# A mixture-of-experts and attention block: the expert gate reads raw tokens instead of normalised ones

## The chip, the cores and the metric

The kernel runs on one core of a Trainium2 chip. The metric is device time in microseconds (us), from the first to the last instruction of the core; lower is better. All tensors of the interface are float32.

## What is computed

The input x holds 16 sequences of 256 tokens of 128 numbers, so 4096 tokens. `LN` is a plain layer norm (eps 1e-5) without weights. Three layers follow each other:

```
x = x + 0.5 * ffn(LN(x))          # first expert layer
x = x + attention(LN(x))          # 16 heads of 8, causal, with relative positions
x = x + 0.5 * ffn(LN(x))          # second expert layer

ffn(xf):                           # xf: the normalised tokens, 4096 x 128
    scores = softmax(xf @ gate_w.T)            # 8 experts
    each expert takes its 512 tokens of highest score (top_k over all tokens)
    y = LN(xf[taken]) * ln_w + ln_b
    out = gelu(y @ fc1[e].T + b1[e]) @ fc2[e].T + b2[e]
    xf[taken] += out * score
    return xf
```

Note that in an expert layer the tokens are normalised twice: once by the outer `LN`, and the taken ones again inside.

## The kernel before

The 4096 tokens lie as 32 tiles of 128 tokens x 128 features in SBUF (`x_sb`). Each engine has its own hand-written instruction stream (`@block.sync`, `.gpsimd`, `.scalar`, `.tensor`, `.vector`), and every order between engines is a semaphore wait written out by hand; there is no planner. An engine works through its own stream strictly in order, so a wait holds up everything written after it.

An expert layer runs in these stages. (1) VectorE takes row statistics with `bn_stats` and `bn_aggr` (L1150, L1155), eight tiles at a time. The square root is ScalarE's (`root`, L673), the inverse deviation is refined on VectorE (L1167 to L1171, `inverse_deviations`). (2) The normalised tokens `xn` are written half by VectorE (L1186), half by ScalarE (L698). (3) TensorE transposes `xn`, four tiles to a PSUM bank (L882, two banks in turn), ScalarE copies the bank to `xnT` (L711), and TensorE computes the gate: for each tile the transposed tokens are the stationary weights and the 8 columns of `gwT` are streamed (L873). The transposition of block k stands before the gate of block k-1, so that a copy has time. (4) VectorE takes the row maximum and subtracts it (L1228, L1229), ScalarE takes the exponential (L716), VectorE sums and scales (L1233 to L1235, which releases `s_scored`). (5) A binary search of 30 steps between VectorE and TensorE (L1252 to L1258, L896) finds each expert's threshold; then token indices are worked out (L909 to L922, L1295, L1300). (6) In parallel to the search, ScalarE writes the twice-normalised tokens from `xn` to `zt` (L720) and the residual into `x_sb` (L724); SyncE stores `zt` as `table` (L410) and `x_sb` (L412). (7) GpSimd gathers rows of the table by index (L567) and adds results back (L578) while TensorE transposes weights and rows (L944, L952) and multiplies (L961, L971). The first gather needs the table stored and the first indices; TensorE needs `fc1`/`fc2` (L407, L408) before L944.

In layer one, the parameters come first: TensorE transposes them into banks 0 and 1 (L851 to L857) before any token, ScalarE copies them out (L678 to L688), and GpSimd splits the relative-position table into bf16 parts (`parts_of_pek`, L543 to L552). SyncE's stream waits for those parts (L415, `s_ext`), issues 12 small loads of them (L421), and only behind these the expert weights of layer one (L407, L408) and, behind those, the table store.

In layer two, the end of attention feeds stage 1: VectorE normalises the attention output (L1455, L1459), TensorE projects it (L1128, eight blocks of four tiles), VectorE adds it to `x_sb` (L1465) and takes the statistics of the next layer (`next_statistics`) and normalises (`next_layer`). The eight projections all stand before the first token transposition in TensorE's stream:

```python
for k in range(NT // 4):              # L1123, TensorE, end of attention
    pe.wait_ge(s_nat, k // 2 + 1)
```

Of the kernel before, what the change touches and what calls it, by code (L numbers as in the profile page):

```python
# [30 lines left out]
def macaron_block(nc, x, wq, wk, wv, wo, pek, pev, gate_w, ln_w, ln_b, fc1s, b1s, fc2s, b2s, out):  # L31
# [22 lines left out]
    with ctx:  # L54
# [37 lines left out]
        gwT, _ = place(E)  # L92
# [9 lines left out]
        vare, s0, r0, rstd, shift = (place(NT)[0] for _ in range(5))  # L102
# [10 lines left out]
        xnT, _ = place(NT * D)  # L113
# [6 lines left out]
        xn = place(NT * D, at_xn)[0].rearrange("p (t d) -> p t d", d=D)  # L120
# [95 lines left out]
        s_xn, s_xna = sem("xn_ready"), sem("xn_ready_by_scalar")  # L216
        s_shift = sem("shifts_ready")
# [51 lines left out]
        B_GATE, B_CNT, B_IDX = 2, 3, (2, 3)  # L269
        H_B, O_B, RANK_B = (4, 5), (6, 7), (4, 5, 6, 7)  # L270
# [98 lines left out]
        def weights_read(n, k):  # L369
            return 2 + n * (NAB + NXB) + NXB + k  # L370
# [13 lines left out]
        def _(sp):  # L384
# [3 lines left out]
            sp.dma_start(logit[0:E, 0:D], gate_w).then_inc(s_par, 16)  # L388
            sp.dma_start(logit[0:E * NC, D:2 * D], b1s.rearrange("e (c p) -> (e c) p", p=P)).then_inc(s_par, 16)
# [111 lines left out]
        def _(pool):  # L501
# [38 lines left out]
            def parts_of_pek():  # L540

                pool.wait_ge(s_trf, 1)
# [124 lines left out]
        def _(act):  # L667
            roots = [0]

# [5 lines left out]
            def parameters():  # L675

                act.wait_ge(s_tr, 1)
                nc.scalar.copy(b1T, tr_bank(0)[:, 0:E * NC])  # L678
                nc.scalar.copy(gwT, tr_bank(0)[:, E * NC:E * NC + E])

                nc.scalar.copy(ext[:, P - 1:3 * P - 1], tr_bank(0)[0:HD, P:3 * P])
                nc.scalar.copy(ext[:, 0:P - 1], tr_bank(0)[0:HD, P:P + 1].to_broadcast([HD, P - 1]))
                nc.scalar.copy(ext[:, 3 * P - 1:3 * P], tr_bank(0)[0:HD, P:P + 1]).then_inc(s_trf, 1)
                act.wait_ge(s_tr, 2)

                nc.scalar.copy(wT[:, 0:2].rearrange("p w (d h) -> p w d h", h=H),
                               tr_bank(1)[:, 0:2 * D].rearrange("p (w h d) -> p w d h", w=2, h=H))
                nc.scalar.copy(wT[:, 2:4], tr_bank(1)[:, 2 * D:4 * D].rearrange("p (w d) -> p w d", w=2)  # L688
                               ).then_inc(s_trf, 1)

            def expert_layer(n):
                tr = 2 + n * TRN + (NXB if n else 0)

                def second_half_of_xn(c):
                    act.wait_ge(s_shift, 4 * n + c + 1)
                    for t in range(8 * c, 8 * c + 8):
                        if t % 4 >= 2:
                            i = nc.scalar.activation(xn[:, t, :], x_sb[:, t, :], ACT.Identity,  # L698
                                                     bias=shift[:, t:t + 1], scale=rstd[:, t:t + 1])
                            if t % 4 == 3:  # L700
                                i.then_inc(s_xna, 1)

                root(QUARTERS[0])
                root(QUARTERS[1])
                if not n:
                    parameters()
                for c in range(4):
                    second_half_of_xn(c)
                    for k in (2 * c, 2 * c + 1):
                        act.wait_ge(s_tr, tr + k + 1)  # L710
                        nc.scalar.copy(xnT[:, 512 * k:512 * k + 512], tr_bank(tr + k)).then_inc(s_trf, 1)  # L711
                    if c < 2:
                        root(QUARTERS[c + 2])
# [424 lines left out]
        def _(dve):  # L1138
# [201 lines left out]
            def attention():  # L1340
# [151 lines left out]
                for c in range(1, 4):  # L1492
                    next_layer(c)
# [31 lines left out]
```

## Time and profile before

| what | value |
|---|---|
| median of 3 runs | 869.0 us (868.12, 869.0, 871.19) |
| profiled execution: span | 873.5 us; no other time of that execution is recorded |
| mean granted TensorE clock | 0.857 of full speed |
| busy: PE / DVE / ACT / POOL | 606.5 / 485.6 / 291.3 / 232.3 us |
| chain that ended last, by engine | PE 38%, DVE 25%, POOL 15%, issue 13%, DMA 6%, ACT 2% |

PE is TensorE's matmuls, PEld its weight loads, DVE is VectorE, ACT is ScalarE, POOL is GpSimd, SPq the DMA-issuing side of SyncE. The span is the profiled execution's; the median is of runs that were not profiled, and lies 4.5 us below it. A float32 matmul appears as two records of the same line, a transposition as one.

### The profile page before, as it was taken

The page shows a single profiled execution, that of the slowest core. Times are in us where ns is not written, and L with a number is a line of the kernel's source. Part 1 is how long each engine was busy: PE and PEld are TensorE (multiplying, and loading weights), DVE is VectorE, ACT ScalarE, POOL GpSimd, SP SyncE. Part 2 cuts the span into 40 slices and gives each one's busy share as a digit, 9 for nine tenths or more (in the row PEclk, how much of TensorE's full clock was granted, in tenths as well). Part 3 has the DMA queues.
Part 4 walks back from the last instruction along what each step waited for, and adds up shares of the span by engine and source line. Part 5 has one row for each costly group of instructions (what it writes and reads, how often), then busy time and mean ns, then how long its engine had stood idle before and what let it go on. Part 6 is the DMA issues. An engine that isn't in the chain of part 4 may idle for free.

```text
span 873.5 us, 25189 instructions
## 1 busy us (share of the span) xinstructions
PE 606.5 (69%) x10830; PEld 486.8 (56%) x10830; DVE 485.6 (56%) x1566; ACT 291.3 (33%) x487; POOL 232.3 (27%) x236
## 2 busy tenths in 40 slices
PE   3711899750674689998999889999864711899850
PEld 2700466540332578887888788888753700466540
DVE  7577422223751458586878677768779367422220
ACT  3580144350443133333333333333312580134310
POOL 5000548865344000000000000014220000558764
PEclk9999999985785669899999999999997555599985
DMA  5552123335389745556556445644462442123332
GB/s 134 179 156 60 39 27 43 45 31 109 122 222 232 144 64 99 76 95 82 97 85 101 76 96 80 113 74 103 87 139 68 154 129 70 36 29 45 44 28 21
DMA packets 104604, 79.30 MB, mean 91 GB/s; under 512 B 25753, under 2 KB 97586, under 8 KB 104370
## 3 DMA queue, kind: packets, MB, share of 16 engines
q1 hardware_dynamic: 91058, 62.78, 34.3%
q0 software_dynamic: 13440, 14.95, 11.0%
q8 instruction: 85, 1.39, 0.8%
q14 instruction: 21, 0.17, 0.1%
HBM read 50.64 MB, written 27.01 MB: 89 GB/s over the span
## 4 chain that ended last, share of the span: by engine, by line
PE 38%; DVE 25%; POOL 15%; issue 13%; DMA 6%; ACT 2%; SPq 1%; DVEq 0%; POOLq 0%; ACTq 0%
PE banks L1032 8%; DVE arena L1390 5%; PE banks L1089 5%; POOL out_dram L578 5%; POOL x_mid L578 5%; PE banks L1058 5%; PE banks L1035 4%; POOL arena L567 3%; PE banks L1099 3%; DMA key_parts<-arena 2%; PE banks L873 2%; DVE arena L1150 2%; PE banks L1050 2%; DMA x_mid<-arena 2%; PE banks L896 1%
## 5 line engine op out<-in xcount | busy, mean ns | idle before, releaser
L812 ACT ACTIVATE arena<-banks 128x1024 f32<-128x1024 f32 x96 | 98.3, 1024 | 198.5 <-PE banks L1058 198.5
L1390 DVE TRANSPOSE_TENSOR_REDUCE arena<-banks 128x32 f32<-128x1024 f32 x96 | 120.0, 1250 | 44.9 <-PE banks L1035 37.5
L1032 PE MATMUL banks<-arena 128*128 128x32 bf16 x3072 | 127.8, 194 | 15.3 <-issue 8.0
L1032 PEld LDWEIGHTS banks<-arena 128*128 128x128 bf16 x3072 | 106.9, 101 | 37.7 <-issue 33.8
L567 POOL DMA_INDIRECT arena<-table,arena x64 | 61.7, 964 | 121.2 <-DVE arena L1300 102.7
L1035 PE MATMUL banks<-arena 96*128 96x64 bf16 x1536 | 81.0, 198 | 5.0 <-issue 5.0
L627 POOL COPY arena<-arena 128x576 f32<-128x576 f32 x8 | 5.3, 667 | 290.8 <-PE banks L1089 287.3
L743 ACT ACTIVATE arena<-banks,arena 128x512 f32<-128x512 f32 x64 | 44.0, 687 | 93.4 <-PE banks L961 93.4
L1058 PE MATMUL banks<-arena 128*128 128x64 bf16 x1536 | 64.3, 197 | 3.3 <-issue 3.3
L961 PE MATMUL banks<-arena 128*128 128x512 f32 x128 | 64.2, 637 | 1.8 <-DVE arena L1332 1.8
L1035 PEld LDWEIGHTS banks<-arena 96*128 96x128 bf16 x1536 | 62.0, 101 | 5.8 <-issue 5.8
L1058 PEld LDWEIGHTS banks<-arena 128*128 128x128 bf16 x1536 | 61.4, 101 | 5.8 <-issue 4.1
L971 PE MATMUL banks<-arena 128*128 128x128 f32 x512 | 62.0, 281 | 1.6 <-ACT arena L743 1.6
L971 PEld LDWEIGHTS banks<-arena 128*128 128x128 f32 x512 | 60.6, 198 | 3.2 <-ACT arena L743 3.2
L896 PE MATMUL banks<-arena 128*128 128x1 bf16 x60 | 11.1, 186 | 66.4 <-DVE arena L1252 66.4
L1099 PE MATMUL banks<-arena 128*32 128x128 f32 x1536 | 54.0, 280 | 4.7 <-issue 4.6
L578 POOL DMA_INDIRECT out_dram<-arena x32 | 50.3, 1571 | 25.0 <-DVE arena L1320 8.7
L578 POOL DMA_INDIRECT x_mid<-arena x32 | 50.2, 1568 | 24.4 <-DVE arena L1320 8.6
L1089 PE MATMUL banks<-arena 128*9 128x128 f32 x1536 | 54.1, 282 | 3.6 <-DVE arena L1419 1.4
L1332 DVE TENSOR_SCALAR arena<-banks,arena 128x512 f32<-128x512 f32 x16 | 12.9, 809 | 68.6 <-PE banks L952 68.6
L1317 DVE TENSOR_TENSOR arena<-banks,arena 128x512 f32<-128x512 f32 x16 | 11.1, 691 | 67.4 <-PE banks L971 25.0
L896 PEld LDWEIGHTS banks<-arena 128*128 128x128 bf16 x60 | 6.2, 104 | 71.9 <-DVE arena L1252 71.9
(184 smaller groups left out, 1009.1 us busy)
## 6 DMA issues: line engine op xcount, KB each, us to landing
query_parts<-arena SPq DMA_DIRECT2D x8, 768.0 KB, 5.6
arena<-query_parts SPq DMA_DIRECT2D x16, 384.0 KB
table<-arena SPq DMA_DIRECT2D x2, 2176.0 KB, 9.4
arena<-in_L_ffn_fc2s_dram SPq DMA_DIRECT2D x4, 1024.0 KB, 10.7
arena<-query_parts SPq DMA_DIRECT2D x16, 256.0 KB
arena<-query_parts SPq DMA_DIRECT2D x32, 128.0 KB
key_parts<-arena SPq DMA_DIRECT2D x8, 384.0 KB, 6.0
arena<-query_parts SPq DMA_DIRECT2D x16, 192.0 KB
```

Of the source, the lines that this page charges most:

```text
L567: pool.indirect_dma_start(out=rows[:, s, :], out_offset=None, in_=table[n], in_offset=bass.IndirectOffsetOnAxis(ap=idx[:, s:s + 1], axis=0 ...
L578: pool.indirect_dma_start(out=total[n], out_offset=bass.IndirectOffsetOnAxis(ap=idx[:, s:s + 1], axis=0), in_=osb[:, e % 2, j, :], in_offs ...
L743: nc.scalar.activation(hT[:, e % 2, c, :], psum[:, H_B[k % 2], :], ACT.Gelu_apprx_tanh, bias=b1T[:, e * NC + c:e * NC + c + 1]).then_inc(s ...
L812: nc.scalar.activation(dst, psum[:, 2 * r:2 * r + 2, :].rearrange("p u (h n) -> p u h n", h=H), ACT.Exp, scale=HD ** -0.5).then_inc(s_prob, 1)
L961: pe.matmul(psum[:, H_B[k % 2], :], w1T[:, e, P * c:P * c + P], yT[:, e % 2, :], start=True, stop=True).then_inc(s_h, 1)
L971: last = pe.matmul(o, hT[:, e % 2, c, P * j:P * j + P], w2T[:, e, c, :], start=(c == 0), stop=(c == NC - 1))
L1032: pe.matmul(sc[:, :, 2 * a:2 * a + 2], rel_k[:, y:y + P], q_st[:, r, :, q0 + 2 * a:q0 + 2 * a + 2], start=(a == 0), stop=False, skip_group ...
L1035: last = pe.matmul(sc[:, 2 * g:2 * g + 2, :], k_two[0:96, r, g, L * b + P * kb:L * b + P * kb + P], q_two[0:96, r, g, :, q0:q0 + 32], star ...
L1058: last = pe.matmul(psum[:, 2 * (s % 3) + u, 64 * g:64 * g + 64], m_wts[:, s % 3, col:col + 1].to_broadcast([P, P]), eye2, start=False, sto ...
L1089: end = pe.matmul(psum[32 * j:32 * j + HD + 1, bank, P * u:P * u + P], v_pair[:, buffer, 2 * batch + kb, 4 * u + j, :], probs[:, blk, H * ...
L1099: end = pe.matmul(psum[32 * j:32 * j + 32, bank, P * u:P * u + P], rel_v[:, HD * x:HD * x + 32], probs[:, blk, :, q0:q0 + 4], start=(kb == ...
L1390: step(v.tensor_reduce(mp, psum[:, 2 * (s % 3):2 * (s % 3) + 2, :].rearrange("p u (h n) -> p (u h) n", n=32), AX.X, ALU.max, apply_transpo ...
```

## The change

The row statistics no longer stand before the gate. Since the layer norm subtracts a mean and scales by the inverse deviation, the gate's logits are `rstd * (x . (w - mean(w)))`: the gate's eight rows are centred once, raw `x_sb` is transposed, and the logits are scaled by `rstd` afterwards. The gate matmul now has `gwT` (8 columns padded to 32) as its stationary weights and streams 512 transposed tokens at once into partitions 32j of a bank, so logits come out by expert; four such blocks are copied by ScalarE (`by_expert`) and transposed back by four transpositions (`logits`). `xn` is gone: `zt` is written from `x_sb` with a scale and bias per row (`row_scale`, `row_bias`). The parameters' transpositions move behind the logits of layer one, `parts_of_pek` moves behind GpSimd's copy of the scores, `gate_w` is loaded from ScalarE's queue after a memset of its 32 lanes, and the projections of the attention output are mixed with the token transpositions of layer two.

```diff
@@ sync / gpsimd
-            sp.dma_start(logit[0:E, 0:D], gate_w).then_inc(s_par, 16)
-            parts_of_pek()
             def expert_layer(n):
                 pool.wait_ge(s_scored, n + 1)
                 pool.tensor_copy(zt[:, :, D:GW]...).then_inc(s_z, 1)
+                if not n:
+                    parts_of_pek()        # waits s_ptrf
@@ scalar
+            act.wait_ge(s_clear, 1)
+            nc.scalar.dma_start(hT[0:E, 1, 2, 0:D], gate_w).then_inc(s_gate, 16)
...
+                def x_turned(k):
+                    act.wait_ge(s_tr, tr + k + 1)
+                    nc.scalar.copy(xT[:, 512 * k:512 * k + 512], tr_bank(tr + k)).then_inc(s_trf, 1)
+                def logits_read(b):
+                    act.wait_ge(s_gated, 2 * n + b + 1)
+                    nc.scalar.copy(by_expert[:, b], psum[:, B_EXPERT[b], :]).then_inc(s_gread, 1)
+                if not n:
+                    gate_weights()        # copies gwT, s_gw
+                for k in range(6):
+                    x_turned(k)
+                logits_read(0)
+                root(ALL)
+                x_turned(6)
+                x_turned(7)
+                root(ALL)
+                logits_read(1)
                 if not n:
                     parameters()
-                for c in range(4):
-                    second_half_of_xn(c)
...
                 act.wait_ge(s_centred, n + 1)
                 nc.scalar.activation(logit, logit, ACT.Exp).then_inc(s_exp, 1)
...
-                    last = nc.scalar.activation(zt[:, t, 0:D], xn[:, t, :], ACT.Identity, scale=rstd[:, t:t + 1])
+                    last = nc.scalar.activation(zt[:, t, 0:D], x_sb[:, t, :], ACT.Identity,
+                                                bias=row_bias[:, t:t + 1], scale=row_scale[:, t:t + 1])
@@ tensor
+            pe.wait_ge(s_const, 1)
+            pe.wait_ge(s_centre, 1)
+            pe.transpose(psum[:, B_PAR[0], 0:32], hT[0:32, 1, 2, 0:D], ident[0:32, 0:32]).then_inc(s_gwT, 1)
...
+                def turn_x(k):
+                    if n:
+                        pe.wait_ge(s_wor, k + 1)
+                    else:
+                        pe.wait_ge(s_x[k // 2], 16)
+                    if k >= 2 or n:
+                        pe.wait_ge(s_trf, n * (NAB + NXB) + k - 1)
...
+                        last = pe.transpose(bank[:, P * c:P * c + P], x_sb[:, 4 * k + c, :], ident)
                 def gate(k):
+                    pe.wait_ge(s_trf, n * (NAB + NXB) + k + 1)
+                    j, b = k % 4, k // 4
+                    last = pe.matmul(psum[32 * j:32 * j + 32, B_EXPERT[b], :], gwT, xT[:, 512 * k:512 * k + 512],
+                                     start=True, stop=True)
+                    if j == 3:
+                        last.then_inc(s_gated, 1)
+                def logits(b):
+                    pe.wait_ge(s_gread, 2 * n + b + 1)
+                    for c in range(4):
+                        last = pe.transpose(psum[:, B_LOGIT[b], P * c:P * c + P], by_expert[:, b, P * c:P * c + P], ident)
+                    last.then_inc(s_logit, 1)
+                if n:
+                    for k in range(4):
+                        project(k)        # the loop of L1123, as a function
+                    pe.wait_ge(s_chr, value_chunks(NP, AV_LATER1))
+                else:
+                    pe.wait_ge(s_gw, 1)
                 for k in range(NXB):
+                    turn_x(k)
                     if k:
                         gate(k - 1)
+                    if n and k in (1, 3):
+                        project(k + 3)
+                        project(k + 4)
+                    if k == 5:
+                        logits(0)
+                gate(NXB - 1)
+                logits(1)
+                if not n:
+                    parameters()          # seven transpositions, s_ptr twice
@@ vector
                 if not n:
+                    v.memset(hT[0:32, 1, 2, 0:D], 0.0).then_inc(s_clear, 1)
+                    centre_gate()         # waits s_const 7 and s_gate; three small steps; s_centre
                     slot_constants()
-                    ...                   # statistics and normalise, chunk by chunk
+                    for c in range(4):
+                        tiles = range(8 * c, 8 * c + 8)
+                        step(row_statistics(x_sb, tiles, True))
+                        last = aggregates(tiles)
+                    step(last)
+                v.tensor_scalar(vare, mv[:, :, 1], EPS, None, ALU.add).then_inc(s_sqrt_in, 1)
+                inverse_deviations()
+                step(v.scalar_tensor_tensor(out=shift, in0=mv[:, :, 0], scalar=-1.0, in1=rstd, op0=ALU.mult, op1=ALU.mult))
...
+                inverse_deviations(into=row_scale)
+                step(v.tensor_tensor(row_bias, shift, row_scale, ALU.mult))
+                v.tensor_tensor(row_scale, rstd, row_scale, ALU.mult).then_inc(s_zin, 1)
+                for b in range(2):
+                    dve.wait_ge(s_logit, 2 * n + b + 1)
...
+                    last = v.tensor_tensor(lv[:, tiles]..., lg, rstd[...].to_broadcast([P, 4, 4, E]), ALU.mult)
+                step(last)
+                step(v.tensor_reduce(lmax, lv, AX.X, ALU.max))
@@ vector, end of attention
                 for c in range(1, 3):
                     next_statistics(c)
-                next_layer(0)
                 residual(3)
-                next_statistics(3)
-                for c in range(1, 4):
-                    next_layer(c)
+                step(next_statistics(3))
```

## Rows read from the trace of the kernel before

**Rows 1.** Timeline of layer one's gate: start, duration, engine, line, operation [idle before].

```profile
6.58 1.65 DVE L1150 BATCH_NORM_STATS2 arena<-arena 128x6 f32<-128x128 f32 x8
...
8.26 0.64 DVE L1155 BATCH_NORM_AGGREGATE arena<-arena 128x2 f32<-128x6 f32 x8
...
13.16 1.06 PE L857 MATMUL banks<-arena 128*128 128x128 f32 x4
...
14.52 0.38 ACT L688 COPY arena<-banks 128x256 f32<-128x256 f32 x1
...
27.14 0.58 ACT L711 COPY arena<-banks 128x512 f32<-128x512 f32 x1 [0.45 <-PE banks L882]
...
28.46 1.09 PE L882 MATMUL banks<-arena 128*128 128x128 f32 x4
...
29.35 1.72 PE L873 MATMUL banks<-arena 128*128 128x8 f32 x8
...
35.37 1.28 ACT L716 ACT_TABLE_LOAD   x1
...
37.85 0.42 DVE L1228 TENSOR_REDUCE arena<-banks 128x32 f32<-128x256 f32 x1 [5.22 <-PE banks L873]
...
38.65 0.34 DVE L1167 RECIPROCAL arena<-arena 128x32 f32<-128x32 f32 x1
...
38.77 0.42 ACT L716 ACTIVATE arena<-arena 128x256 f32<-128x256 f32 x1 [2.12 <-DVE arena L1229]
...
39.69 0.35 DVE L1171 RECIPROCAL arena<-arena 128x32 f32<-128x32 f32 x1
...
40.74 0.59 DVE L1235 TENSOR_TENSOR arena<-arena 128x256 f32<-128x256 f32 x1
```

**Rows 2.** Timeline of layer two's start: the same columns.

```profile
651.99 2.02 PE L1128 MATMUL banks<-arena 128*128 128x128 f32 x16 [1.48 <-DVE arena L1465]
...
662.51 1.23 DVE L1459 TENSOR_TENSOR arena<-arena 128x1024 f32<-128x1024 f32 x1
...
663.79 3.79 PE L1128 MATMUL banks<-arena 128*128 128x128 f32 x16 [5.33 <-DVE arena L1459]
...
670.69 1.27 DVE L1465 TENSOR_TENSOR arena<-arena,banks 128x512 f32<-128x512 f32 x2
...
696.54 0.59 DVE L1235 TENSOR_TENSOR arena<-arena 128x256 f32<-128x256 f32 x1
```

**Rows 3.** Stretches: us; PE, PEld, DVE, ACT, POOL busy; PE clock, DMA share, GB/s.

```profile
265.00:270.00 5.00, 2.04 (x2) 0.50 (x2) 0.30 (x1) 1.88 (x5) 3.28 (x3) 0.50 1.00 235
...
661.00:663.00 2.00, 0.00 (x0) 0.00 (x0) 1.97 (x5) 0.00 (x0) 0.00 (x0) 0.62 0.00 0
...
684.00:694.00 10.00, 9.61 (x46) 9.46 (x46) 1.09 (x6) 4.71 (x9) 0.00 (x0) 0.50 0.30 105
```

**Rows 4.** Timeline of two float32 matmuls of 512 columns, in attention.

```profile
255.44 1.10 PE L1003 MATMUL banks<-arena 128*128 128x512 f32 x2 [0.37 <-DVE arena L1358]
...
265.45 2.04 PE L1003 MATMUL banks<-arena 128*128 128x512 f32 x2 [2.75 <-DVE arena L1358]
```

**Rows 5.** Timeline: GpSimd's parts beside VectorE, and what SyncE issues behind them.

```profile
14.17 0.50 POOL L543 CAST arena<-arena 8x384 bf16<-8x384 f32 x1 [7.62 <-ACT arena L683]
...
16.37 0.84 DVE L1168 TENSOR_TENSOR arena<-arena 128x8 f32<-128x8 f32 x1
...
18.56 2.86 DVE L1186 TENSOR_SCALAR arena<-arena 128x128 f32<-128x128 f32 x4
...
20.18 0.90 POOL L552 TENSOR_TENSOR arena<-arena 8x383 bf16<-8x383 f32 x1
...
21.11 8.12 SPq L421 DMA_DIRECT2D arena<-arena  x12
...
33.73 6.39 SPq L408 DMA_DIRECT2D arena<-in_L_ffn_fc2s_dram  x1
```

**Rows 6.** Timeline: the first gather of layer one.

```profile
93.18 1.22 POOL L567 DMA_INDIRECT arena<-table,arena  x1 [51.17 <-DVE arena L1300]
```

More of the change, by code:

```diff
@@ L91, in macaron_block @@
         ones_row, _ = place(P)
-        gwT, _ = place(E)
+        gwT, _ = place(32)
+        gw_mean = place(1)[0]
         b1T, _ = place(E * NC)
@@ L101, in macaron_block @@
         mv = place(NT * 2)[0].rearrange("p (t s) -> p t s", s=2)
-        vare, s0, r0, rstd, shift = (place(NT)[0] for _ in range(5))
+        vare, s0, r0, rstd, shift, row_scale, row_bias = (place(NT)[0] for _ in range(7))
         x_sb, _ = place(NT * D)
@@ L675, in parameters @@
             def parameters():
[L677 to L684, printed above, removed]
+                act.wait_ge(s_ptr, 1)
@@ L704, in expert_layer @@
-                root(QUARTERS[1])
+                tr = n * TRN + (NXB if n else 0)
+                def x_turned(k):
[6 more added lines that the diff above has]
+                    gate_weights()
@@ L714, in expert_layer @@
-                root(ALL)
                 act.wait_ge(s_centred, n + 1)
@@ new lines, in _, with parameters @@
+            pe.wait_ge(s_centre, 1)
+            pe.transpose(psum[:, B_PAR[0], 0:32], hT[0:32, 1, 2, 0:D], ident[0:32, 0:32]).then_inc(s_gwT, 1)
+            def parameters():
+                pe.wait_ge(s_const, 9)
+                pe.wait_ge(s_par, 128)
+                pe.wait_ge(s_gw, 1)
+                bank = psum[:, B_PAR[0], :]
+                pe.transpose(bank[:, 0:E * NC], hT[0:E * NC, 1, 1, 0:D], ident[0:E * NC, 0:E * NC])
+                for t in range(2):
+                    last = pe.transpose(bank[0:HD, P + P * t:2 * P + P * t], hT[:, 1, 0, HD * t:HD * t + HD], ident)
+                last.then_inc(s_ptr, 1)
+                for i in range(4):
+                    last = pe.transpose(psum[:, B_PAR[1], D * i:D * i + D], hT[:, 0, i, 0:D], ident)
+                last.then_inc(s_ptr, 1)
@@ L1160, in _, with inverse_deviations @@
             roots = [0]
-            def inverse_deviations(tiles=range(NT), done=None):
+            def inverse_deviations(tiles=range(NT), into=rstd):
                 a = slice(tiles[0], tiles[-1] + 1)
@@ L1170, in inverse_deviations, with normalise, centre_gate @@
                 step(v.tensor_scalar(r0[:, a], r0[:, a], 0.5, None, ALU.mult))
[L1171 to L1177 removed]
+                step(v.reciprocal(into[:, a], r0[:, a]))
+            def normalise(src, dst, done, tiles=range(NT)):
                 inverse_deviations(tiles)
[L1179 to L1182 removed]
                 for t in tiles:
[L1184 to L1185 removed]
                     i = v.tensor_scalar(dst[:, t, 0:D], src[:, t, :], mv[:, t, 0:1], rstd[:, t:t + 1],
                                         ALU.subtract, ALU.mult)
[L1188 removed]
+                    if t % 4 == 3:
                         i.then_inc(done, 1)
+            def centre_gate():
+                dve.wait_ge(s_const, 7)
+                dve.wait_ge(s_gate, 16)
+                gate = hT[0:E, 1, 2, 0:D]
+                step(v.tensor_reduce(gw_mean[0:E], gate, AX.X, ALU.add))
+                step(v.tensor_scalar(gw_mean[0:E], gw_mean[0:E], -1.0 / D, None, ALU.mult))
+                v.tensor_scalar(gate, gate, gw_mean[0:E], None, ALU.add).then_inc(s_centre, 1)
             def slot_constants():
```

146 lines of the change are left out of this document (51 added, 95 removed).

## The prediction

> **What bounds the kernel now.** I read the chain of waits first, over both expert layers, then the timeline of each stretch on it, then the granted clock. From the first token to the exponential of a layer the chain runs through TensorE: block after block it transposes four tiles and multiplies them with the gate [rows 1], and VectorE stands idle for 5.22 us before L1228 until the last gate matmul is there. From that point to the release of the scores there are only short steps, and behind them a binary search whose every step waits for the one before. So each microsecond by which the scores (the end of L1235: 41.33 us in layer one [rows 1], 697.13 us in layer two [rows 2]) come earlier is a microsecond of the whole, as long as the table and the weights are in place when the search ends. The first gather starts at 93.18 us [rows 6], 51.85 us behind the scores. The sum below is therefore two shifts of the scores, less what is added in the search.
>
> **TensorE's price of a block.** Before: 1.09 us for four transpositions and 1.72 us for eight records of the gate, from the start at 28.46 to the end at 31.07 us 2.6 us with their overlap [rows 1], and blocks follow each other without a gap. Layer two shows the same durations at a granted clock of 0.50 [rows 3], so they are those of the lower level, 1.2 GHz; in layer one the column says 1.00 before the first change it records, and the durations say 1.2 GHz. After: the same four transpositions, about 0.96 us when they follow others, and one float32 matmul of 512 streamed columns. That matmul took 2.04 us from start to end where the clock stood at 0.50 and 1.10 us at about full clock [rows 3, 4]. Both contain a tail of some 0.25 us that overlaps with what follows, so I take 1.75 us low, 0.9 us high. A block then costs 2.7 us low and, with transpositions at about half, 1.5 us high. No row has only 32 weight columns: the upper bound is the row (128 columns), the lower bound a quarter of it, 0.45 us. I take the row, since it is the same number of streamed columns. The Trainium skill, page "TensorE: Matmul & The Clock Gate", section "Back-to-back issue gap", gives the spacing by the number of streamed columns alone; by that rule the padding buys nothing and the change pays 512 columns for what had been four loads of weights, which speaks against it at the low clock. So the gate by itself is not cheaper (1.75 against 1.5 us). The gain lies elsewhere: TensorE no longer waits for statistics, roots and normalised tiles.
>
> **Layer one.** Removed ahead of the first transposition: the parameters and one quarter's statistics and root. Added: a memset, the load of the gate on ScalarE's queue, three small VectorE steps, one transposition, one copy. Constants are there at 5.1 us; with 0.7 us of VectorE, 0.4 us of TensorE and 0.3 us of ScalarE the first token transposition starts at 6.9 us, if the gate's 4 KB have landed by 5 us. They travel beside 2 MB of tokens, of which the first quarter is in by 6.58 us [rows 1]. Bounds: nothing, or 4 us if they queue behind all of x. Then at the low clock 8 x 2.7 = 21.6, two groups of back-transpositions 2.0, and ScalarE's last copy 0.9: the logits are complete at 31.4 us. VectorE does not set this: four times (1.65 + 0.64) from 7.5 us ends at 16.7 us, the two root-and-refine chains (38.65 to 40.04, 1.4 us each [rows 1]) end while TensorE still multiplies. SyncE and the x loads cost nothing.
>
> Behind the logits stands a new wait. ScalarE's exponential sits behind `parameters()`, and the table load of 1.28 us, which ran at 35.37 us ahead of need [rows 1], comes only after those copies. TensorE needs 1.7 us for the seven transpositions (1.06 for the last four), ScalarE's last two copies end 0.9 us later, then 1.28 for the table and 0.42 for the exponential: exponential done 4.35 us after the logits, where three VectorE steps of 0.3 to 0.4 us alone would have allowed 1.9. I charge these 2.4 us fully. From its end to the scores 1.4 us. Scores at 31.4 + 4.35 + 1.4 = 37.15 us: **gain 4.2 us**. If the clock rises during the gate (at about 14 us), 5.4 blocks of 1.5 instead of 2.7 and shorter back-transpositions bring the logits to 25 us: gain 10.6 us.
>
> **The search of layer one.** GpSimd's nine instructions for the bf16 parts move from 14.17 to 21.08 us [rows 5], where VectorE had slack, to just behind the scores. In rows 5 a VectorE tensor_tensor of 0.17 us took 0.84 us and ended with GpSimd's instruction, and four tensor_scalars of together 1.1 us took 2.86. In the search two of five VectorE steps have two SBUF inputs. Five GpSimd instructions of 0.9 us have two inputs; each catches VectorE on average 0.3 us into a 0.6 us gap: 5 x 0.55 = **2.7 us lost**. Bounds: nothing (if the search gets in first each time), and 5 x 0.9 = 4.5 us. The Trainium skill, page "SBUF: State Buffer", section "Who interferes with whom", lets a VectorE instruction with two SBUF inputs block against any GpSimd instruction that reads SBUF, casts too; by that, estimated at the full 6.9 us of the parts, the total would be 4 us higher. In rows 5 the first cast at 14.17 us stands beside undisturbed statistics, which have one input, and decides nothing.
>
> **SyncE's queue in layer one.** Its stream waits for these parts, spends 8.12 us on the 12 loads [rows 5], some 10.3 us on the weights (29.8 to 40.1, the last issue being 6.39 us of it [rows 5]) and then stores the table, 9.4 us to landing on the profile's list of DMA issues. With scores at 37.1: parts at 45, loads issued at 53, weights at 64, table at about 75, residual at about 84. First gather at 37.1 + 51.85 + 2.7 = 92 us, scatters later. Cost nothing, cover 17 us.
>
> **Layer two.** The projections 4 to 7 are now interleaved. TensorE has done the first four at 654.0 us [rows 2] and can transpose at once, since the first tiles of x are complete; VectorE ends the last normalisation at 663.74 us as before [rows 2], so blocks 0 to 2 run in a gap where TensorE idled and where the clock fell (the stretch from 661 us, [rows 3]). The last two projections: 2.02 us warm, 3.79 us low [rows 2]; they start at 663.6. residual(3), before at 670.69 [rows 2], starts at 668.2, because root, refinement and normalisation no longer stand ahead. Statistics of the last eight tiles end at 671.8. ScalarE's order now bites: `x_turned(6)` stands behind `root(ALL)`, which waits for those statistics. TensorE has block 6 transposed at 669.8 but its copy ends at 672.9; gates 6 and 7, the copy and the back-transposition bring the logits to 676.3. The second refinement ends at 676.7, just later, so VectorE sets the pace: three steps to 678.2, exponential (table load hidden), scores at 680.0: **gain 17.1 us** at the high clock. If the clock falls at 665 us, logits at about 680 and gain 13 to 14 us; low throughout, 11.2 us. Nothing in table, weights or residual is late here: SyncE's weight loads start 2.5 us earlier. ScalarE's `zt` costs the same.
>
> **Sum.** Layer one at the low clock 4.2 - 2.7 = 1.5; layer two at the high clock 17.1; together 18.6 us. The profiled span is 873.5 us and becomes 855; the median of unprofiled runs is 869.0, 4.5 us below, and I carry the difference over: 869.0 - 18.5 = 850.5 us.
>
> **Rivals.** (a) The clock rises in layer one too: 10.6 - 2.7 + 17.1 = 25 us, 844 us. For it: gate matmuls stream for 1.75 of each 2.7 us, where before 22 us of transpositions and 8-column matmuls did not raise it. Against: only 32 of 128 weight columns are in use, which no row shows. Chance 0.3. (b) The clock stays or falls low in both layers: 1.5 + 11.2 to 13.5, 13 to 15 us less, 855 us. Chance 0.2; a late gate load (up to 4 us) lies on this side too, 859 us. (c) Slower: GpSimd's parts are starved by VectorE in the search, instead of the other way round. If they get room only when the search has ended (about 77 us), they end at 84; SyncE's 8.1 us of loads, 10.3 us of weights and the table's 9.4 us follow, so the first gather waits for the table until 112.5 us, 19.3 us behind the 93.18 of before [rows 6]. Less layer two's gain of 17.1 that is 2.2 us slower, 871 us; with layer two's 11.2 at the low clock 8 us slower, 877 us. It costs something once the parts end behind 64 us, and decides the sign behind 82. Against it: at 14 to 21 us GpSimd's parts kept their durations and it was VectorE that stretched [rows 5]. Chance 0.05. (d) Something else follows the scores and hides the shift (a transfer, the attention's loads): gain under 3 us, 867 us. Against: nothing between scores and gathers waits for anything but the search. Chance 0.05. The forecast's own mechanism has 0.4.
>
> **Range and chances.** From (a) with its better bounds (no loss in the search) down to 842; up to (b) with a late gate load and the full 4.5 us in the search, 861. About 2.6 us, 0.3%, is what a measurement of this kernel tells from no change. Faster by more than that 0.91, same 0.04, slower 0.05: of (c) and of what is left over.
>
> **What would show it.** In the changed profile: the first transposition near 7 us; logits of layer one near 31 us (25 if warm); a gate matmul of 1.1 or 2.0 us; the exponential's table load behind the parameter copies with VectorE idle about 2.4 us; VectorE steps of 0.15 us stretched in the first 7 us of the search, then steps of 1.16 us again; the table store far ahead of the first gather. In layer two: transpositions between projections from 654 us, granted clock 1.00 through 661 to 663, `x_turned(6)` held by the root until 672, scores near 680. I am wrong if the first gather does not move with the scores, or if the parts end after the search.

## The result, and the profile after

The changed kernel takes 843.9 us (median; 840.9 to 851.6), against 870.1 us (868.1 to 873.3) for the kernel before on the same chip: ratio 0.971, 95% interval [0.967, 0.975]. In a second comparison on another chip the same two kernels gave 846.5 against 868.2 us, 0.976 [0.971, 0.981]. So the gain is 22 to 26 us. The forecast was 850.5 us; the time that came is that of rival (a), 844 us. One of the four executions of a later variant, expf, took 1313 us beside some 843 us for the other three and is left out of its median.

I read the profile after in the order of the prediction. First layer one on the timeline: start, duration, engine, line, operation; in brackets the idle time before it and what ended it.

```profile
6.68 1.97 PE L895 MATMUL banks<-arena 128*128 128x128 f32 x8 [0.28 <-ACT arena L677]
...
8.58 1.92 PE L902 MATMUL banks<-arena 128*32 128x512 f32 x2
...
10.43 0.84 PE L895 MATMUL banks<-arena 128*128 128x128 f32 x4
...
11.20 1.05 PE L902 MATMUL banks<-arena 128*32 128x512 f32 x2
...
12.18 0.66 PE L895 MATMUL banks<-arena 128*128 128x128 f32 x4
...
22.18 0.66 PE L910 MATMUL banks<-arena 128*128 128x128 f32 x4 [0.68 <-ACT arena L708]
...
24.19 0.43 DVE L1280 TENSOR_TENSOR arena<-arena 128x256 f32<-128x256 f32 x1
24.55 1.28 ACT L723 ACT_TABLE_LOAD   x1
25.85 0.42 ACT L723 ACTIVATE arena<-arena 128x256 f32<-128x256 f32 x1
...
27.14 0.59 DVE L1285 TENSOR_TENSOR arena<-arena 128x256 f32<-128x256 f32 x1
```

The first token transposition starts at 6.68 us, so the gate's 4 KB had landed in time. The gate matmul takes 1.92 us once and 1.05 us from 11.2 us on. Four transpositions take 0.66 us from 12.18 us on; those at 10.43 us, with 0.84 us, lie between that and the 1.09 us of before [rows 1]. So TensorE left 1.2 GHz between 10.4 and 11.2 us, behind its first gate matmul, and a block of transpositions and gate costs 1.56 us. The granted-clock column shows 1.00 on both sides of the rise; only the durations tell it. The logits are complete at 22.84 us, the scores at 27.73 us, against 41.33 us [rows 1].

The same view of the search behind them, VectorE and GpSimd side by side (POOL L549 has two inputs, POOL L554 is a cast):

```profile
30.43 0.85 POOL L549 TENSOR_TENSOR arena<-arena 8x384 bf16<-8x384 f32 x1
...
30.81 0.49 DVE L1304 TENSOR_TENSOR arena<-arena 128x1 int32<-128x1 int32 x1
...
33.62 0.50 POOL L554 CAST arena<-arena 8x383 bf16<-8x383 f32 x1
...
34.01 0.15 DVE L1304 TENSOR_TENSOR arena<-arena 128x1 int32<-128x1 int32 x1
```

A step of 0.15 us takes 0.49 us when it starts beside a GpSimd instruction with two inputs, and ends with it (31.30 against 31.28 us). Five steps are stretched so (0.30, 0.49, 0.47, 0.49, 0.49 us). GpSimd keeps its own durations and ends at 35.05 us. Rival (c) had it the other way round.

Layer two, timeline:

```profile
642.76 1.05 PE L902 MATMUL banks<-arena 128*32 128x512 f32 x2
...
657.80 0.18 DVE L1258 TENSOR_SCALAR arena<-arena 128x32 f32<-128x32 f32 x1
658.02 0.23 ACT L682 ACTIVATE arena<-arena 128x32 f32<-128x32 f32 x1 [1.71 <-DVE arena L1258]
658.16 1.05 ACT L704 COPY arena<-banks 128x512 f32<-128x512 f32 x2
...
658.78 1.53 PE L902 MATMUL banks<-arena 128*32 128x512 f32 x4 [1.06 <-ACT arena L704]
...
661.57 0.66 PE L910 MATMUL banks<-arena 128*128 128x128 f32 x4 [1.26 <-ACT arena L708]
...
662.76 0.20 DVE L1268 TENSOR_TENSOR arena<-arena 128x32 f32<-128x32 f32 x1
664.29 0.42 ACT L723 ACTIVATE arena<-arena 128x256 f32<-128x256 f32 x1 [1.48 <-DVE arena L1280]
...
665.58 0.59 DVE L1285 TENSOR_TENSOR arena<-arena 128x256 f32<-128x256 f32 x1
```

The copies of `x_turned(6)` and `x_turned(7)` wait behind the root, as predicted. The logits (662.23 us) and the second refinement (662.96 us) end close together, the refinement 0.7 us later. The windows of layer two (busy time and count per engine, then PEclk):

```profile
636.00:641.00 5.00, 4.03 (x19) 3.77 (x18) 4.97 (x8) 0.00 (x0) 1.06 (x2) 0.50 0.49 112
641.00:643.00 2.00, 1.94 (x11) 1.60 (x10) 2.00 (x7) 0.85 (x2) 0.00 (x0) 0.67 0.79 221
643.00:648.00 5.00, 5.00 (x29) 2.95 (x28) 4.44 (x19) 1.08 (x3) 0.00 (x0) 1.00 0.03 8
648.00:658.00 10.00, 8.45 (x44) 4.36 (x42) 9.78 (x54) 3.36 (x5) 0.00 (x0) 1.00 0.08 10
658.00:663.00 5.00, 2.19 (x8) 0.69 (x8) 3.94 (x19) 3.18 (x6) 0.00 (x0) 0.98 1.04 331
```

The first projections ran at 1.2 GHz. The rise lies at about 642 us, inside the second window, and so behind projections and transpositions but ahead of layer two's first gate matmul at 642.76 us; from 643 us TensorE is at 2.4 GHz, and it stays there to the logits.

To compare kernels whose parts shift, I read the same marks off each timeline (us): the scores of both layers, the first gather of layer one, GpSimd's memset at the start of attention, VectorE's first output normalisation of four tiles at its end.

| kernel | scores 1 | to gather | scores 1 to attention | attention to normalisation | normalisation to scores 2 | scores 2 to end | span |
|---|---|---|---|---|---|---|---|
| before | 41.33 | 51.85 | 168.87 | 433.68 | 53.25 | 176.37 | 873.5 |
| after | 27.73 | 52.40 | 169.96 | 431.68 | 36.80 | 176.53 | 842.7 |
| after again | 28.41 | 52.38 | 170.23 | 433.48 | 36.35 | 176.13 | 844.6 |
| g8 | 32.27 | 52.39 | 169.61 | 429.96 | 36.16 | 176.10 | 844.1 |
| g8_stream | 35.46 | 52.36 | 169.64 | 432.42 | 38.93 | 175.45 | 851.9 |
| proj_first | 28.02 | 52.38 | 170.20 | 435.98 | 42.32 | 174.98 | 851.5 |
| gate_sp | 32.72 | 52.38 | 169.36 | 431.33 | 36.07 | 175.52 | 845.0 |
| expf | 27.24 | 52.49 | 167.64 | 433.37 | 36.59 | 176.26 | 841.1 |
| order | 27.83 | 52.40 | 169.89 | 431.02 | 36.91 | 173.75 | 839.4 |
| best | 26.80 | 52.49 | 169.62 | 434.20 | 36.94 | 175.54 | 843.1 |
| no_parts | 27.35 | 51.09 | 168.73 | 434.64 | 36.05 | 175.73 | 842.5 |
| before_1 | 41.23 | 51.90 | 169.31 | 434.72 | 53.26 | 174.78 | 873.3 |
| pad7 | 27.23 | 52.55 | 169.56 | 426.85 | 36.07 | 175.59 | 835.3 |
| expf_pad7 | 26.29 | 52.66 | 170.09 | 424.20 | 36.06 | 175.86 | 832.5 |

The column "scores 1 to attention" includes the one before it. Between the two profiled executions of before and after the difference is 13.60 (scores of layer one) - 1.09 + 2.00 (attention) + 16.45 (layer two) + rest (-0.16) = 30.8 us. Attention differs by 1.8 us between two executions of the changed kernel (after, after again) and by 6 us over the variants with the same buffers, so the two differences in front of the scores, 13.6 and 16.45 us, are what is firm. The medians of the unprofiled executions differ by 22 to 26 us only; where the 5 to 9 us between that and 30.8 us go is not shown.

### The profile page after: what moved, and what is told of

The parts are those of the page before. It is cut to its first block, busy times and chain, and to the rows that moved or that the text cites. A ratio compares the mean times of both kernels' runs of the same rounds, so it can differ in the third digit from the quotient of the medians.

```text
span 842.7 us, 24933 instructions
## 1 busy us (share of the span) xinstructions
PE 602.6 (72%) x10750; PEld 465.7 (55%) x10750; DVE 474.5 (56%) x1504; ACT 290.2 (34%) x454; POOL 231.0 (27%) x236
## 4 chain that ended last, share of the span: by engine, by line
PE 49%; POOL 15%; DVE 13%; issue 11%; DMA 7%; ACT 2%; SPq 1%; DVEq 0%; POOLq 0%; ACTq 0%
PE banks L1077 12%; PE banks L1144 7%; PE banks L1134 6%; PE banks L1103 6%; POOL out_dram L581 5%; PE banks L1080 5%; POOL x_mid L581 5%; POOL arena L570 3%; DMA key_parts<-arena 3%; DMA x_mid<-arena 2%; PE banks L1095 2%; DVE arena L1440 1%; PE banks L1006 1%; PE banks L954 1%; PE banks L941 1%
## 5 line engine op out<-in xcount | busy, mean ns | idle before, releaser
L820 ACT ACTIVATE arena<-banks 128x1024 f32<-128x1024 f32 x96 | 101.7, 1059 | 196.4 <-PE banks L1103 196.4
L1077 PEld LDWEIGHTS banks<-arena 128*128 128x128 bf16 x3072 | 106.0, 100 | 33.6 <-issue 29.7
L1144 PE MATMUL banks<-arena 128*32 128x128 f32 x1536 | 64.5, 304 | 4.0 <-issue 3.9
L1103 PEld LDWEIGHTS banks<-arena 128*128 128x128 bf16 x1536 | 60.4, 99 | 3.9 <-issue 2.2
L941 PE MATMUL banks<-arena 128*128 128x1 bf16 x60 | 11.2, 186 | 66.2 <-DVE arena L1302 66.2
L1144 PEld LDWEIGHTS banks<-arena 128*32 128x32 f32 x1536 | 48.1, 113 | 8.5 <-issue 6.0
## 6 DMA issues: line engine op xcount, KB each, us to landing
arena<-in_L_ffn_fc2s_dram SPq DMA_DIRECT2D x4, 1024.0 KB, 10.4
```

Source lines behind the costliest of these rows:

```text
L820: nc.scalar.activation(dst, psum[:, 2 * r:2 * r + 2, :].rearrange("p u (h n) -> p u h n", h=H), ACT.Exp, scale=HD ** -0.5).then_inc(s_prob, 1)
L1077: pe.matmul(sc[:, :, 2 * a:2 * a + 2], rel_k[:, y:y + P], q_st[:, r, :, q0 + 2 * a:q0 + 2 * a + 2], start=(a == 0), stop=False, skip_group ...
L1103: last = pe.matmul(psum[:, 2 * (s % 3) + u, 64 * g:64 * g + 64], m_wts[:, s % 3, col:col + 1].to_broadcast([P, P]), eye2, start=False, sto ...
L1144: end = pe.matmul(psum[32 * j:32 * j + 32, bank, P * u:P * u + P], rel_v[:, HD * x:HD * x + 32], probs[:, blk, :, q0:q0 + 4], start=(kb == ...
```

## The experiments

### What lifts the clock in layer one: g8 and g8_stream

Theory A: the 512-column matmuls raise the clock, 32 weight columns or not. Its rival: it is that TensorE works without gaps, whatever the form. g8 keeps the new order of work and gives the gate its old form of four 8-column matmuls, with which ScalarE's copy by expert and the back-transpositions fall away; g8_stream does the same, with the 512-column matmul ahead of them, its result unread.

```diff
-    last = pe.matmul(psum[32 * j:32 * j + 32, B_EXPERT[b], :], gwT, xT[:, 512 * k:512 * k + 512], ...)
+    for c in range(4):
+        o = psum[:, B_LOGIT[b], P * c + 32 * j:P * c + 32 * j + E]
+        last = pe.matmul(o, xT[:, 512 * k + P * c:512 * k + P * c + P], gwT[:, 0:E], start=True, stop=True)
```

> The gate of the changed kernel in its old form: four matmuls per block with the raw transposed tokens as weights and 8 streamed columns; no copy by expert, no back-transpositions. Theory A (the matmuls of 512 streamed columns are what raised TensorE's clock at 10.4 us in layer one): without them the durations stay those of 1.2 GHz, a block costs 0.95 + 1.5 = 2.5 us, the logits of layer one come near 27.5 us instead of 22.8, those of layer two 1 to 3 us later; about 851 us. Rival B (the form does not matter, the work only had to start early; any dense work raises the clock): blocks of 1.6 us, no back-transposition, logits of layer one near 20.5 us, 840 us.

> As g8, but each block also issues the one matmul of 512 columns of the changed kernel, whose result nobody reads. Theory A: the clock rises near 10.4 us as in the changed kernel, the eight records of 8 columns then cost some 0.9 us instead of 1.5, a block 0.66 + 0.94 + 0.9 = 2.5 us, logits of layer one near 26 us. If 512-column streams with 32 weight columns do not raise the clock, a block costs 0.95 + 1.75 + 1.5 = 4.2 us and the logits come near 40 us.

g8, TensorE's timeline near the end of layer one's gate, and its windows:

```profile
20.02 1.09 PE L893 MATMUL banks<-arena 128*128 128x128 f32 x4
20.91 1.71 PE L902 MATMUL banks<-arena 128*128 128x8 f32 x8
```

```profile
14.00:20.00 6.00, 6.00 (x30) 6.00 (x31) 2.45 (x19) 2.25 (x4) 0.00 (x0) 1.00 0.01 2
```

g8_stream, TensorE's timeline:

```profile
13.20 1.92 PE L900 MATMUL banks<-arena 128*32 128x512 f32 x2
15.04 1.29 PE L904 MATMUL banks<-arena 128*128 128x8 f32 x8
...
16.76 1.05 PE L900 MATMUL banks<-arena 128*32 128x512 f32 x2
17.73 1.06 PE L904 MATMUL banks<-arena 128*128 128x8 f32 x8
```

In g8 TensorE has no idle time from 10 us on (6.00 of 6.00 us in the window shown, 4.00 of 4.00 and 8.00 of 8.00 in those around it), and still the transpositions take 1.09 us and the gate 1.71 us to the end, the durations of before [rows 1]. With the same work and the extra stream, the clock rises at about 15.5 us, behind two 512-column matmuls and not behind one as in the changed kernel: the eight records of the gate's old form take 1.29 us at 15.04 us and 1.06 us from then on. The logits are there at 30.57 us instead of the 26 us expected, as the rise came 5 us late. Work without gaps did not lift the clock in this stage; the 512-column stream did, with a quarter of the weight columns in use.

g8's scores come at 32.27 us, 4.5 us behind after's. So of the 13.6 us of layer one 9.1 come with the new order of work alone (41.33 to 32.27 us) and 4.5 with the gate's new form.

g8 takes 846.4 us, 0.974 [0.968, 0.981], where 851 us were expected; that interval overlaps the changed kernel's, so the 4.5 us show on the timeline only. g8_stream ran once, 853.7 us. g8's layer two is no slower (36.16 us), although its clock fell at about 657 us (0.99 from 655 to 657 us, 0.50 from 657 to 659 us). There statistics, root and refinement on VectorE set the end. But g8 has no copy and no back-transposition behind its last gate, so it does not show that the changed kernel would lose nothing at the lower clock: there the logits are only 0.7 us ahead of the refinement.

### The order of layer two: proj_first

All eight projections first, as before; raw tokens otherwise.

```diff
-    for k in range(4):
+    for k in range(8):
         project(k)
...
-        if n and k in (1, 3):
-            project(k + 3)
-            project(k + 4)
```

> The changed kernel with all eight projections of the attention output ahead of the first token transposition of layer two, as before the change. Theory (the interleaving carries part of layer two's gain): the eight blocks start only behind the last projection, logits of layer two about 5 us later (near 667 us of the changed kernel's profile instead of 662.2), the layer's scores 4.5 us later, layer one unchanged, total 4 to 5 us above the changed kernel. Rival (the statistics of the last eight tiles and the two refinement chains set the pace anyway): under 1 us.

The stretch to the scores is 42.32 instead of 36.80 us, and the whole 849.2 us, 0.976 [0.970, 0.981]. So of the 16.45 us of layer two some 5.5 come from the interleaving. Part of this goes with the clock: in proj_first the granted clock stands at 0.50 from 655 to 660 us, and the last two projections take 3.78 us, where in after it is 1.00 at that place. The other 11 us are what is left for gating raw tokens; they come by subtraction, and no run changes that alone.

### The gate's load: gate_sp

The load moves from ScalarE's queue to SyncE's, behind the four loads of x.

```diff
-    act.wait_ge(s_clear, 1)
-    nc.scalar.dma_start(hT[0:E, 1, 2, 0:D], gate_w).then_inc(s_gate, 16)
...
+    sp.wait_ge(s_clear, 1)
+    sp.dma_start(hT[0:E, 1, 2, 0:D], gate_w).then_inc(s_gate, 16)
```

> The changed kernel with the gate's 4 KB loaded from SyncE's queue behind the four token loads, instead of from ScalarE's. Theory (its place matters, as the work of TensorE and VectorE both start from it): VectorE's centring starts near 8 to 12 us instead of 5.1, the first token transposition 3 to 6 us later, the scores of layer one 1.5 to 5 us later. Rival (hidden): under 0.5 us.

TensorE's timeline, the centred gate's transposition and the first token transposition:

```profile
11.56 0.28 PE L859 MATMUL banks<-arena 32*128 32x32 f32 x1 [11.56 <-DVE arena L1225]
12.12 1.97 PE L895 MATMUL banks<-arena 128*128 128x128 f32 x8 [0.28 <-ACT arena L677]
```

The first transposition starts at 12.12 instead of 6.68 us and the scores come 5.0 us later. The place on ScalarE's own queue, beside the loads of x instead of behind them, is worth 5 us in front of the scores. The one execution of gate_sp took 846.75 us, inside the changed kernel's range, so on the whole the 5 us do not show.

### What the parts cost in the search: no_parts

GpSimd's nine steps become two memsets; the relative keys are left out.

```diff
-    step(pool.tensor_copy(ext_part[:, 0], ext))
-    ...
+    pool.memset(ext_part, 0.0).then_inc(s_ext, 1)
+    pool.memset(step_part, 0.0).then_inc(s_ext, 1)
```

> The changed kernel with GpSimd's nine steps that split the relative keys into bf16 parts replaced by two memsets, so the relative keys of attention are left out of the computation. Theory (they cost the search of layer one 1.4 us, hidden in part by a loop that runs 0.9 us faster in both layers than before the change): from the scores to the first gather 50.97 us as in layer two, instead of 52.4. Rival (they cost only the 0.55 us by which the stretch grew): 51.8 us.

From the scores to the first gather it takes 51.09 us, within 0.1 of layer two's 50.99 in after; with the parts 52.40. They cost 1.3 us. Its one execution took 844.2 us.

### Parameters behind the exponential, and the refinement's place: expf, order, best

after_again is the changed kernel once more, beside the three. expf puts ScalarE's `parameters()` behind the exponential in layer one. The diff shows expf's move; the run also adds two waits that the new order needs, GpSimd's for `s_const` ahead of the scores' copy and TensorE's for `s_ptrf` behind the search. order moves VectorE's second refinement behind the centring of the logits and, on ScalarE in layer two, `x_turned(6)` and `x_turned(7)` ahead of the root. best has both.

```diff
-    if not n:
-        parameters()
     act.wait_ge(s_centred, n + 1)
     nc.scalar.activation(logit, logit, ACT.Exp).then_inc(s_exp, 1)
+    if not n:
+        parameters()
```

> The changed kernel once more, to narrow the ratio and to see whether its attention is really shorter. By the profiles the two expert layers lost 12.5 and 16.5 us, together 29, while the timed medians differ by 26; the theory that attention is untouched expects a ratio near 0.967 to 0.971 and an attention stretch (from the last scatter of layer one to the first normalisation of its outputs) of 431 to 434 us in both.

> The changed kernel with ScalarE's parameter copies of layer one behind the exponential instead of ahead of it. Theory (copies and the late table load hold up the exponential): it runs near 24.6 us instead of 25.85, scores of layer one 1.2 us earlier, everything behind them 1.2 us earlier. Rival (the table load is no earlier, or the parts of GpSimd now reach further into the search and take it back): under 0.4 us.

> The changed kernel with two edits: VectorE's second refinement stands behind the logits' steps, and in layer two ScalarE copies transposed blocks 6 and 7 before the root, with a one-column root ahead to load the table. Theory (in layer two the in-order root and VectorE's own chain, not TensorE, set the end): logits complete near 661.2 instead of 662.2 us, exponential near 662.6 instead of 664.3, scores of layer two 1.7 us earlier, layer one 0.3 us. Rival (TensorE's blocks set the pace): no change in layer two beyond 0.3 us.

> Both edits, of expf and of order, together. Layer one: exponential near 24.2 us instead of 25.85, layer two near 662.6 instead of 664.3; together 3.4 us below the changed kernel, ratio to the kernel before near 0.966 where the changed kernel has 0.970.

ScalarE's timeline in expf, and then that of ScalarE and VectorE in order (layer two):

```profile
22.85 1.28 ACT L722 ACT_TABLE_LOAD   x1
25.36 0.42 ACT L722 ACTIVATE arena<-arena 128x256 f32<-128x256 f32 x1 [1.23 <-DVE arena L1282]
```

```profile
658.46 0.23 ACT L682 ACTIVATE arena<-arena 128x32 f32<-128x32 f32 x1
658.73 0.35 DVE L1212 RECIPROCAL arena<-arena 128x32 f32<-128x32 f32 x1 [2.12 <-ACT arena L682]
...
662.44 0.35 DVE L1212 RECIPROCAL arena<-arena 128x32 f32<-128x32 f32 x1
...
664.12 0.19 DVE L1288 TENSOR_TENSOR arena<-arena 128x32 f32<-128x32 f32 x1
664.23 0.41 DVE L1290 TENSOR_REDUCE arena<-arena 128x32 f32<-128x256 f32 x1
```

In expf the table is loaded ahead of need and the exponential starts with its input; the scores come 0.5 to 1.2 us earlier (27.24 against 27.73 and 28.41). Order was expected to bring layer two's scores 1.7 us forward, and nothing is won. Two things take it back. The root now waits behind `x_turned(7)`: it starts at 658.46 us, 1.9 us behind its input of 656.60 us, where in after it starts 0.04 us behind its own (657.98, 658.02), and VectorE stands idle for it. And the exponential is issued at 662.79 us and done by 663.21, but VectorE is still refining until 664.31, so the sum of the exponentials waits for VectorE itself: the refinement was moved out of one chain into the next one. Counted from the end of the statistics, order's exponential starts 6.2 us later and after's 6.3 us later, so order did not try an earlier exponential. The whole: 842.9, 843.6 and 844.4 us for expf, order and best, beside 846.5 us for after_again; the intervals (0.970 [0.962, 0.978], 0.972 [0.966, 0.979], 0.972 [0.967, 0.977], 0.976 [0.971, 0.981]) overlap and tell none of them apart. The 3.4 us expected of best are not confirmed, and after_again's ratio lies above the 0.967 to 0.971 expected.

### Where SBUF buffers start: pad7, before_1, expf_pad7

In attention two groups were slower in every changed kernel, though no line of theirs is touched. The groups of instructions of before (busy us, mean ns of one):

```profile
L812 ACT ACTIVATE arena<-banks 128x1024 f32<-128x1024 f32 x96 | 98.3, 1024 | 198.5 <-PE banks L1058 198.5
...
L1099 PE MATMUL banks<-arena 128*32 128x128 f32 x1536 | 54.0, 280 | 4.7 <-issue 4.6
```

and of after:

```profile
L820 ACT ACTIVATE arena<-banks 128x1024 f32<-128x1024 f32 x96 | 101.7, 1059 | 196.4 <-PE banks L1103 196.4
...
L1144 PE MATMUL banks<-arena 128*32 128x128 f32 x1536 | 64.5, 304 | 4.0 <-issue 3.9
```

The change places 24 + 1 + 64 = 89 more words ahead of `x_sb`, so every later buffer that had started at a multiple of four words (16 bytes) starts one word past it. pad7 adds seven words and restores the 16-byte boundary; before_1 adds one word to the kernel before and leaves it; expf_pad7 is expf with the seven words.

```diff
     vare, s0, r0, rstd, shift, row_scale, row_bias = (place(NT)[0] for _ in range(7))
+    place(7)
```

> The changed kernel with 7 unused words placed ahead of x_sb, so that every later buffer stands 96 words instead of 89 behind its old place (x_sb at word 3248 instead of 3241; 3152 before the change). Theory (the change's 89 new words moved attention's buffers off a 16-byte boundary, and TensorE's matmuls on pieces of four words of probs and ScalarE's exponential pay for it): busy time of the relative-value matmuls back from 64.5 to about 54 us and of the exponential from 101.7 to 98.3 us, attention 2 to 6 us shorter on average, total 840 to 843 us. Rival (the longer busy times lie beside other work): busy times fall, the total stays at 845 to 847 us. If alignment is not the cause, the busy times stay.

> The kernel before with one unused word ahead of x_sb, so that the later buffers lose their alignment as in the changed kernel. Theory: its relative-value matmuls go from 54 to 64.5 us busy, its exponential from 98.3 to 101.7 us, and the total rises by 2 to 6 us, ratio 1.002 to 1.007. Rival: busy times rise, total unchanged within 0.2%.

> The edits of expf and of pad7 together, the version that should beat both kernels: 1 us from the exponential and 2 to 6 us from attention, 839 to 843 us, ratio to the kernel before near 0.967.

Groups of instructions of pad7, then of before_1:

```profile
L821 ACT ACTIVATE arena<-banks 128x1024 f32<-128x1024 f32 x96 | 98.4, 1025 | 196.4 <-PE banks L1104 196.3
...
L1145 PE MATMUL banks<-arena 128*32 128x128 f32 x1536 | 54.7, 282 | 5.5 <-issue 5.5
```

```profile
L813 ACT ACTIVATE arena<-banks 128x1024 f32<-128x1024 f32 x96 | 101.6, 1059 | 198.0 <-PE banks L1059 198.0
...
L1100 PE MATMUL banks<-arena 128*32 128x128 f32 x1536 | 62.6, 301 | 5.4 <-issue 5.4
```

One word makes both groups slow in the old kernel, seven words make them fast in the new: the start address is shown to be their cause. That 16 bytes is the boundary that counts is not shown: only one word past it was tried, and in the two quick layouts `x_sb` starts at word 3152 or 3248, both multiples of 64 bytes as well. What it costs the whole is less clear. pad7 takes 839.2 us, 0.965 [0.960, 0.970], and expf_pad7 835.7 us, 0.961 [0.956, 0.967], the fastest kernel of the study and ahead of both given ones; against the changed kernel's 0.971 and 0.976 pad7 gives 5 to 10 us, its interval clear of one of the two and overlapping the other. These ratios are each to the kernel before on the same chip, as the variants ran on different chips. But before_1 is at 1.0025 [0.999, 1.006], so in the old kernel the same 8.6 us of extra TensorE time cost 5 us at most and perhaps nothing. Where the rest of pad7's gain in attention (426.85 us) comes from stays open. The Trainium skill, page "Advanced Engine Details and Errata", section "SBUF Cachelines", says that SBUF has 16-byte cachelines and that reaching a different one with each access costs time; the two groups agree in their direction, 3% (activation) and 8% (matmul) a piece.

## Why the prediction was right or wrong

**The clock in layer one: the step that failed.** "Then at the low clock 8 x 2.7" was the choice between two rows, and "no row shows 32 weight columns" the reason for it. The clock rose between 10.4 and 11.2 us, behind the first gate matmul. Blocks of 1.56 us (the forecast's warm value was 1.5) brought the logits to 22.84 us, not 31.4, and 2 us ahead even of rival (a)'s 25, which had the rise at 14 us. g8 and g8_stream show the 512-column stream to be the cause. The prediction had named the argument for a rise and given it 0.3; the unused weight columns decided against it, and they did not matter. What I did argue of the columns held: the matmul costs by its 512 streamed columns (1.05 against 1.10 us [rows 4], 1.92 against 2.04 us [rows 3]).

**The start.** The first transposition was forecast for 6.9 us and came at 6.68; the load landed at the lower bound of "nothing, or 4 us". gate_sp shows that the upper bound was real and even too low: there the first transposition comes 5.4 us later and the scores 5.0 us.

**Behind the logits: mechanism right, size off.** The table load is behind the parameter copies and VectorE idles for it: 1.2 us (24.62 to 25.85), not 2.4, because the second refinement, still on VectorE, and TensorE's warm transpositions use up the rest. expf gets it back: counted from the logits, the exponential starts 1.8 us behind them (23.54 to 25.36 us) instead of 3.0 (22.84 to 25.85 us).

**The search: mechanism right, size off.** 1.3 us (no_parts) instead of 2.7. GpSimd's two-input steps held VectorE by 0.15 to 0.34 us each; a cast left the 0.15 us of the step at 34.01 us as they were, and a step of 0.16 us beside an earlier cast took 0.23 (at 30.13 us). The alternative sum in the prediction by the Trainium skill, page "SBUF — State Buffer", section "Who interferes with whom", counts every GpSimd instruction that reads SBUF, casts too, at the full 6.9 us; the measured 1.3 us and the step at 34.01 us speak against that, and the measurement decides.

**SyncE's queue.** Cost nothing, as argued: the table's store is issued at 52.90 us, 27 us before the first gather at 80.13.

**Layer two.** 16.45 against the forecast's 17.1 us, at the high clock as said, with `x_turned(6)` held and VectorE's refinement last. Whether a falling clock would have cost 3 to 4 us, as the prediction says, stays open: g8's clock fell and it lost nothing, but its chain behind the gate is shorter.

**What was not in the sum.** Buffer addresses, above: the new scalars were costed as nothing. And the binary search became 0.9 us shorter in layer two (51.87 to 50.99 us) with its lines unchanged, which the last section shows.

With the failed step corrected, rival (a)'s sum, 25 us, and the measured 22 to 26 us agree. Some of this is luck: in front of the scores and the gathers the profiles show 30 us (13.6 and 16.45, less 0.55 and plus 0.9 in the searches), 5 us more than rival (a) had, and the whole did not gain them. The misplaced buffers may be part of what took them back (pad7 gives 5 to 10 us, before_1 perhaps nothing); the rest is not shown. The forecast's own combination, low clock in layer one and high clock in layer two, did not occur; the time lies in the range because the range held rival (a).

## What to carry to other kernels

- Form of the work can matter through the clock more than through its own price: g8's 8-column block costs 2.45 us and the 512-column block 1.56, because in layer one only the latter lifted TensorE from 1.2 to 2.4 GHz.
- Ask of a critical chain which engine ends it last before giving it a faster one: in layer two VectorE's statistics, root and refinement end last, and moving the refinement behind the logits (order) won nothing: VectorE still had to do it before its next step, and its root came later.
- Whoever adds a small buffer ahead of large ones should give the large ones back the alignment that they had (here a multiple of 16 bytes), and look at the mean durations of groups that the change doesn't touch.

## What the runs showed of the hardware

- A word's shift of the SBUF buffers lengthened a 128x128 float32 matmul record from 280 to 301 ns and a 128x1024 activation from 1024 to 1059 ns.
- TensorE, busy without a gap for 18 us (10 to 28 us in g8) with transpositions and 8-column matmuls, stayed at 1.2 GHz. In layer two of the changed kernel the clock rose behind projections and transpositions alone, ahead of the first 512-column matmul.
- The search's loop end costs less in all the changed kernels. Below are VectorE's timelines in layer two, of before, then of after; the bracket is the gap that the loop's branch leaves. Five such gaps per layer (0.81 and four of 0.54 us, against 0.42 and four of 0.41 us) make the 0.9 us; in layer one they make 0.5 us. The code's place in memory may be behind it; no run tried that.

```profile
705.36 0.48 DVE L1252 TENSOR_SCALAR_CACHE_REDUCE arena<-arena 128x256 bf16<-128x256 f32 x1 [0.81 <-DVE arena L1259]
...
711.86 0.48 DVE L1252 TENSOR_SCALAR_CACHE_REDUCE arena<-arena 128x256 bf16<-128x256 f32 x1 [0.54 <-DVE arena L1259]
```

```profile
674.02 0.48 DVE L1302 TENSOR_SCALAR_CACHE_REDUCE arena<-arena 128x256 bf16<-128x256 f32 x1 [0.42 <-DVE arena L1309]
...
680.40 0.48 DVE L1302 TENSOR_SCALAR_CACHE_REDUCE arena<-arena 128x256 bf16<-128x256 f32 x1 [0.41 <-DVE arena L1309]
```
